# A fused attention and feed-forward kernel: ScalarE's and VectorE's follow-up steps emitted later in their engines' orders

**Profiler page.** How to read it: one execution, slowest core, us unless ns; L and a number is a source line. 1 busy time by engine, 2 the same in 40 slices (tenths; PEclk the granted TensorE clock), 3 DMA queues, 4 the chain that set the end, 5 groups by cost and what they waited for, 6 DMA issues and landing times.

```text
span 4996.8 us, 66262 instructions; the slowest of 8 cores (4974.8 to 4996.8 us)
## 1 busy us (share of the span) xinstructions
PE 4493.4 (90%) x23032; PEld 1647.7 (33%) x23032; DVE 3156.6 (63%) x3186; ACT 2895.6 (58%) x3177; POOL 200.2 (4%) x385
## 2 busy tenths in 40 slices
PE   5899999879998898888999999898999998889997
PEld 2333333223332332223333333233333333334443
DVE  3767766548877777677877777778777773330001
ACT  2667777566666766665566667665666664212121
POOL 0000000000000000000000000000000000000000
PEclk9999999989999999999999999899999999999998
DMA  6433333336655655656666666566666667779896
GB/s 182 129 104 101 103 84 79 78 79 132 125 119 121 120 117 115 127 120 136 141 126 123 127 130 124 127 126 145 123 129 128 125 124 132 141 149 152 147 153 126
DMA packets 180482, 620.99 MB, mean 124 GB/s; under 512 B 17472, under 2 KB 56512, under 8 KB 130240
## 3 DMA queue, kind: packets, MB, share of 16 engines
q0 software_dynamic: 54432, 396.39, 44.3%
q1 hardware_dynamic: 125728, 220.38, 15.3%
HBM read 959.58 MB, written 53.48 MB: 203 GB/s over the span
## 4 chain that ended last, share of the span: by engine, by line
PE 70%; DVE 11%; ACT 10%; issue 5%; DMA 3%; DVEq 0%; ACTq 0%; SPq 0%
PE psF L857 29%; PE psO L450 9%; PE psS L432 8%; PE psF L815 7%; ACT wtil L77 7%; PE psF L326 5%; PE psF L345 4%; PE psF L902 4%; DVE acc L489 2%; DVE tmp L867 2%; DVE rec L520 1%; ACT tmp L77 1%; DVE acc L490 1%; PE psF L456 1%; PE psF L738 1%
## 5 line engine op out<-in xcount | busy, mean ns | idle before, releaser
L77 ACT ACTIVATE wtil<-psS,rk 128x1024 bf16<-128x1024 f32 x2048 | 2150.1, 1110 | 700.9 <-PE psS L432 681.1
L857 PE MATMUL psF<-fb,wring 128*128 128x512 bf16 x8192 | 1903.6, 385 | 15.0 <-ACT fb L77 7.4
L857 PEld LDWEIGHTS psF<-fb,wring 128*128 128x128 bf16 x8192 | 761.1, 99 | 1113.6 <-issue 302.2
L489 DVE TENSOR_TENSOR acc<-acc,wtil 128x1024 f32<-128x1024 f32 x722 | 884.6, 1225 | 132.0 <-ACT wtil L77 59.9
L490 DVE TENSOR_TENSOR acc<-acc,wtil 128x1024 f32<-128x1024 f32 x722 | 884.5, 1225 | 77.7 <-DVE acc L489 3.2
L432 PE MATMUL psS<-qring,kring 64*128 64x512 bf16 x3072 | 504.2, 387 | 253.5 <-ACT wtil L77 252.9
L867 DVE SCALAR_TENSOR_TENSOR tmp<-tmp,psF 128x512 f32<-128x512 f32 x256 | 175.9, 687 | 839.4 <-ACT tmp L77 839.0
L450 PE MATMUL psO<-wtil,vring 128*64 128x512 bf16 x3072 | 490.9, 397 | 6.1 <-ACT wtil L77 5.5
L815 PE MATMUL psF<-ln,wring 128*128 128x512 bf16 x2048 | 464.9, 383 | 16.5 <-DVE tmp L826 16.3
L77 ACT ACTIVATE tmp<-psF,he 128x512 f32<-128x512 f32 x256 | 175.8, 687 | 475.3 <-PE psF L857 473.5
L74 POOL DMA_DIRECT2D wring<-wb x360 | 189.9, 528 | 3823.5 <-PE psS L432 2379.3
(11 more groups left out here) (108 smaller groups left out, 2339.7 us busy)
## 6 DMA issues: line engine op xcount, KB each, us to landing
wring<-wb POOLq DMA_DIRECT2D x360, 1024.0 KB, 9.5
kring<-K_sc SPq DMA_DIRECT2D x192, 256.0 KB, 4.6
vring<-V_sc SPq DMA_DIRECT2D x192, 256.0 KB, 5.8
xrb<-xr SPq DMA_DIRECT2D x64, 512.0 KB, 3.8
xTb<-xT POOLq DMA_DIRECT2D x18, 1024.0 KB, 10.5
K_sc<-kblk SPq DMA_DIRECT2D x16, 1024.0 KB, 5.0
V_sc<-vblk SPq DMA_DIRECT2D x16, 1024.0 KB, 12.4
io<-xT SPq DMA_DIRECT2D x32, 256.0 KB, 5.2
```

What stands on the lines that cost most here:

```text
L77: return self.emit("act", lambda e: e.activation(out, in_, func, **more), waits)
L489: d = E("dve", lambda e: e.tensor_tensor(dst, dst, wt[:, 0:1024], ALU.add), [sig[0]] + self.now("dve"))
L857: i = e.matmul(self.psF[bk][:], wt[:, ic * 128:(ic + 1) * 128], src[:, ic * QT:(ic + 1) * QT], start=(ic == 0), stop=(ic == NCH - 1))
```

**Old kernel.**

- time, median: 4998.83 us
- profiled execution, its own time: 4998.35 us
- its span on the slowest core (the eight: 4974.8 to 4996.8): 4996.8 us
- PE, TensorE matmul, busy: 4493.4 us (90%)
- DVE, VectorE, busy: 3156.6 us (63%)
- ACT, ScalarE, busy: 2895.6 us (58%)
- chain that ended last, share by engine: PE 70%, DVE 11%, ACT 10%, issue 5%, DMA 3%
- mean granted TensorE clock on that core: 0.969

**Reference program.**

```
x [2, 8192, 1024];  LN = layer norm without weights, eps 1e-5;  16 heads of 64
q, k, v = LN(x) @ Wq.T, LN(x) @ Wk.T, LN(x) @ Wv.T
w = sigmoid(q k^T / 8);  w = w / (w.sum(-1) + 1e-6)
x = x + LN((w v) @ Wo.T)
t = LN(x)
h = silu(t @ w1.T * s1) * (t @ w2.T * s2)     # 1024 -> 4096
h = gelu(h @ h1.T * hs1)                      # 4096 -> 4096, exact (erf)
h = gelu(h @ h2.T * hs2)                      # 4096 -> 4096
x = x + LN(h @ w3.T * s3)                     # 4096 -> 1024
```

**Change tried.** Follow-up steps are no longer emitted where their matmul is; `put_off` keeps them, and `tick`, called once per item after the attention batch, emits those that are due. Erf, product and scaling of an h piece come after one, two and three items; the four steps of the attention's normalisation after one to four; the copies of Wo's and w3's results, ScalarE's steps behind the layer norms and the copies behind y after one. The first step of the normalisation that ScalarE took with the row sums in PSUM goes to VectorE. The h and w3 quarters wait only for the eight tiles of h that they read, in place of all 32. At the start, the weights of V are loaded before the first rows for the statistics, each of the four weight folds has its own token and the statistics are emitted between the projections. The last two query projections keep their queries in eight buffers in place of two. The final layer norm adds into its load buffers, four in place of two, and stores from there.

```diff
+
+    def put_off(self, ticks, fn):
+
+        self.steps.append((self.ticks + ticks, fn))
+
+    def tick(self):
+        self.ticks += 1
+        due = [fn for t, fn in self.steps if t <= self.ticks]
+        self.steps = [(t, fn) for t, fn in self.steps if t > self.ticks]
+        for fn in due:
+            fn()
...
+        self.qst8 = [P(f"qst8_{i}", QT, BF16, 12 + i) for i in range(8)]
...
+        toks["wv"] = [self.dma("sy", self.stgB[:, sl], self.wqkv["wv"][:, sl], f"ld_wv{i}")
+                      for i, sl in enumerate(quarter)]
...
-        for t in range(2):
-            self.stats_tile(t)
...
         self.w_ok["wv"] = self.fold(self.stgB, self.wbf["wv"], toks["wv"], 1)
-        for it in items[4:8]:
+        for i, it in enumerate(items[4:8]):
+            self.stats_tile(i)
...
+        toks = []
         for g in range(4):
-            sums = bass.AP(self.psS, o, [[2048, 128], [0, 2], [1, 1024]])
-            pair = lambda t, g=g: bass.AP(t, g * 2 * D, [[NCD * D, 128], [D, 2], [1, D]])
-            d = self.emit("dve", lambda e, sums=sums, pair=pair: e.scalar_tensor_tensor(
-                pair(dst), sums, -1.0 / D, pair(stg), ALU.mult, ALU.add), [last])
-        self.s_free[slot] = [d]
-        return [d]
+            sums = bass.AP(self.psS, o + g * 256, [[2048, 128], [0, NCD], [1, 256]])
+            cols = lambda t, g=g: bass.AP(t, g * 256, [[NCD * D, 128], [D, NCD], [1, 256]])
+            toks.append(self.emit("dve", lambda e, sums=sums, cols=cols: e.scalar_tensor_tensor(
+                cols(dst), sums, -1.0 / D, cols(stg), ALU.mult, ALU.add), [last]))
+        self.s_free[slot] = [toks[-1]]
+        return toks
...
-            t = E("pe", mm, [self.xtok[pos]] + self.w_ok["wk"] + fw)
+            t = E("pe", mm, [self.xtok[pos], self.w_ok["wk"][oc // 2]] + fw)
...
-                i = oc % 2
-                d = E("dve", lambda e: e.tensor_mul(self.qst[i][:], self.psF[bk][:], self.Rb[:]),
+                i = oc % 2 if pos < NBLK else oc
+                dst = (self.qst if pos < NBLK else self.qst8)[i]
+                d = E("dve", lambda e: e.tensor_mul(dst[:], self.psF[bk][:], self.Rb[:]),
                       [t] + self.rb_ok + self.qst_free[i])
-                self.q_st = self.dma("sy", self.Q_sc[b, oc], self.qst[i][:], f"st_q{i}", [d])
-                self.qst_free[i] = [self.q_st]
+                self.qst_free[i] = [self.dma("sy", self.Q_sc[b, oc], dst[:], f"st_q{i}", [d])]
...
-        def first():
-            a = self.act(self.rhi[:], sums, AF.Copy, s_w + self.rh_free)
-            d = E("dve", lambda e: e.tensor_tensor(self.rlo[:], sums, self.rhi[:], ALU.subtract), [a] + self.rh_free)
-            self.acc_w = [a, d]
...
+        st = {}
+
+        def high():
+            st["a"] = self.act(self.rhi[:], sums, AF.Copy, s_w + self.rh_free)
+
+        def low():
+            st["d"] = E("dve", lambda e: e.tensor_tensor(self.rlo[:], sums, self.rhi[:], ALU.subtract),
+                        [st["a"]] + self.rh_free)
+            self.acc_w = [st["a"], st["d"]]
+
+        def total():
+            bk, fw = self.bank()
+
+            def mm(e):
+                for h in range(2):
+                    for s, r in enumerate((self.rhi, self.rlo)):
+                        i = e.matmul(self.psF[bk][h * 64:h * 64 + 64, :], self.onesb[:, 0:64],
+                                     r[:, h * 512:h * 512 + 512], start=(s == 0), stop=(s == 1))
+                return i
+            t = E("pe", mm, [st["a"], st["d"]] + fw)
+            self.rh_free = [t]
+            if more is None:
+                r = E("dve", lambda e: e.tensor_scalar_add(self.rec[:], self.psF[bk][:], EPS_ATT),
+                      [t] + self.rec_free)
+            else:
+                r = E("dve", lambda e: e.scalar_tensor_tensor(self.rec[:], self.psF[bk][:], EPS_ATT, more,
+                                                              ALU.add, ALU.add), [t] + self.rec_free)
+            self.give(bk, [r])
+            st["r"] = r
+
+        def divide():
+            r = E("dve", lambda e: e.reciprocal(self.rec[:], self.rec[:]), [st["r"]])
+            r = E("dve", lambda e: e.tensor_mul(self.obuf[:, hp * QT:(hp + 1) * QT], o_src, self.rec[:]),
+                  [r] + o_w + self.ob_free)
+            self.rec_free = [r]
+            self.otmp_free = [r]
+            self.ob_ok = [r]
+            self.n_norm += 1
+        for k, fn in enumerate((high, low, total, divide)):
+            self.put_off(k + 1, fn)
...
+            self.ln_ok[k] = None
...
+            def rstd():
+                a = self.act(r[:], r[:], AF.Ln, [st["d"]], bias=self.epsl[:, 0:1])
+                a = self.act(r[:], r[:], AF.Exp, [a], scale=-0.5)
+                self.ln_ok[k] = [a, st["d"]]
+            if lag:
+                self.put_off(lag, small)
+            else:
+                small()
+            self.put_off(lag + 1, rstd)
+            load()
...
-            a = self.act(A(oc), self.psF[bk][:], AF.Copy, [t] + self.asq_free)
-            a = self.act(SQ(oc), self.psF[bk][:], AF.Square, [t])
-            self.give(bk, [a])
-            self.a_ok = [a]
+            def out():
+                a = self.act(A(oc), self.psF[bk][:], AF.Copy, [t] + self.asq_free)
+                a = self.act(SQ(oc), self.psF[bk][:], AF.Square, [t])
+                self.give(bk, [a])
+                self.a_ok = [a]
+            self.put_off(1, out)
...
-            a = self.act(self.y1b[:, c * QT:(c + 1) * QT], y, AF.Copy, [d] + self.w12_pe)
-            a = self.act(self.y1sq[c][:], y, AF.Square, [d])
-            self.y_ok = [a]
+
+            def copies():
+                a = self.act(self.y1b[:, c * QT:(c + 1) * QT], y, AF.Copy, [d] + self.w12_pe)
+                a = self.act(self.y1sq[c][:], y, AF.Square, [d])
+                self.y_ok[c] = [a]
+            if c == 0:
+                self.y_ok = {}
+            self.put_off(1, copies)
...
             wt, ww = self.w_use(blk)
             if part == 0:
                 st["bk"], st["fw"] = self.bank()
-                if oc == 0:
-                    st["rdy"] = self.fb1_ok if which == 1 else self.fb2_ok
             bk = st["bk"]
+            rdy = (self.fb1_tok if which == 1 else self.fb2_tok)[part * 8 + 7]
             def mm(e):
                 for ic in range(part * 8, part * 8 + 8):
                     i = e.matmul(self.psF[bk][:], wt[:, ic * 128:(ic + 1) * 128], src[:, ic * QT:(ic + 1) * QT],
                                  start=(ic == 0), stop=(ic == NCH - 1))
                 return i
-            t = E("pe", mm, ww + st["rdy"] + (st["fw"] if part == 0 else []))
+            t = E("pe", mm, ww + rdy + (st["fw"] if part == 0 else []))
             if part < 3:
                 return
             self.w_done(blk)
-            s, sw = self.tslot()
-            u, uw = self.tslot()
-            a = self.act(self.tmp[s][:], self.psF[bk][:], AF.Erf, [t] + sw, scale=he[:, oc:oc + 1])
-            d = E("dve", lambda e: e.scalar_tensor_tensor(self.tmp[u][:], self.tmp[s][:], 1.0, self.psF[bk][:],
-                                                          ALU.add, ALU.mult), [a] + uw)
-            self.t_free[s] = [d]
-            self.give(bk, [d])
-            if which == 1:
-                w = self.fin_w
-            else:
-                w = []
-            a = self.act(dst[:, oc * QT:(oc + 1) * QT], self.tmp[u][:], AF.Copy, [d] + w, scale=hh[:, oc:oc + 1])
-            self.t_free[u] = [a]
-            if which == 1:
-                self.fb2_ok = [a]
-            else:
-                self.fb1_ok = [a]
+            hold = {}
+
+            def erf():
+                s, sw = self.tslot()
+                a = self.act(self.tmp[s][:], self.psF[bk][:], AF.Erf, [t] + sw, scale=he[:, oc:oc + 1])
+                hold["s"], hold["a"] = s, a
+
+            def product():
+                s, (u, uw) = hold["s"], self.tslot()
+                d = E("dve", lambda e: e.scalar_tensor_tensor(self.tmp[u][:], self.tmp[s][:], 1.0, self.psF[bk][:],
+                                                              ALU.add, ALU.mult), [hold["a"]] + uw)
+                self.t_free[s] = [d]
+                self.give(bk, [d])
+                hold["u"], hold["d"] = u, d
+
+            def scaled():
+                u = hold["u"]
+                w = self.fin_w if which == 1 else []
+                a = self.act(dst[:, oc * QT:(oc + 1) * QT], self.tmp[u][:], AF.Copy, [hold["d"]] + w,
+                             scale=hh[:, oc:oc + 1])
+                self.t_free[u] = [a]
+                (self.fb2_tok if which == 1 else self.fb1_tok)[oc] = [a]
+            for k, fn in enumerate((erf, product, scaled)):
+                self.put_off(k + 1, fn)
         for oc in range(NCH):
             for part in range(4):
                 items.append(Item(8, lambda oc=oc, part=part: item(oc, part), (q, base + oc), part == 3))
...
+            rdy = self.fb1_tok[part * 8 + 7]
...
```

(150 more changed lines are left out.)

**Outcome.** New time over old: 0.931, so faster.

The changed kernel takes 4651.7, 4652.3 and 4654.9 us, against 4998.8 us: a ratio of 0.931, 95% interval 0.929 to 0.933, or 346 us less. (Executions in which the cores of a die were clocked down, two of the five of this kernel, are left out here and in all that follows.)

A forecast was written before the change was run, and what follows sets the result against it. TensorE was taken to bound the kernel from 1400 to 4100 us, busy 2442 of 2700 us. Savings of 190 + 35 + 25 + 9 + 10 = 269 us gave about 4730 us, range 4630 to 4860.

The forecast's parts named there:

- The main step: From 1400 to 4100 us: score matmuls wait 209.6 us for sigmoids behind ScalarE's stalled scaling; reordering should nearly remove the stalls.
- A clause of that step: Where attention and feed-forward run together: ScalarE stands 188.2 us in the scaling, waiting for VectorE's product behind its additions.
- The waits: From 1400 to 4100 us: 165 of 209.6 us of score matmuls' waits go, and 25 of 28.8 in the normalisation.
- 190 for waits: From 1400 to 4100 us: sum of the savings counted for score matmuls' waits, 165 us, and the normalisation, 25 us.
- 35 for the clock: From 1400 to 4100 us: granted clock of 0.97 to 0.98 costs some 65 us; fewer interruptions give 35 back.
- the eight query buffers and the moved loads: Eight query buffers and moved loads together: counted for another 10 us.
- the fold's tokens: At the start: finer tokens take the fold's 9.2 us wait.
- the last chain: w3's wait for the last scaling: finer tokens take about 25 of 30.4 us.
- The rival: Held-back steps keep psF banks longer, so TensorE waits for banks; 200 of 209.6 us return, about 4930 us; held unlikely.

**Why the prediction was right, and where its sum fell short.**

The forecast was 4730 us, as the sum of 269 us taken off; the kernel took about 4653, inside the range of 4630 to 4860 and 77 us beyond the sum. The mixed stages are, in what follows, the three stages in which the feed-forward chain of one query tile and the attention of the next run together: 3146.4 us before, 2885.1 after.

**The main step held.** It said that TensorE bounds the mixed stages, that it loses its time in score matmuls that wait for late sigmoids, and that these are late because ScalarE, which takes its instructions in order, stands in the scaling until VectorE's product is there. That is the main cause of the measured outcome. With the scaling alone kept back by three items in the kernel before, and nothing else of the change but the finer tokens (the signals that a reader of h waits for) that this needs, it took about 4815 us in place of 4999: 184 of the 346 us. The score matmuls' waits in the mixed stages went from 251.9 to 125.2 us. What the tokens are worth in the 184 was not measured alone. From the other side, the changed kernel with Erf, product and scaling at their old place took 4839 us, 186 more, and with only the scaling kept back 4681. The Trainium skill states in "PSUM — Partial Sum Buffer", section "Engine vs sequencer instructions", that the queues of ScalarE and VectorE are strict FIFO; the trace before agrees: sigmoids whose scores were ready at 1509.09 us began at 1510.84, behind a scaling that stood 0.89 us.

**A clause of that step was wrong.** It put the product behind VectorE's additions. In the mixed stages before, VectorE stood idle waiting for Erf ahead of 155 products (412.2 us in all), so there no addition delayed them. What ScalarE stands for is then the bare way to VectorE and back, 0.89 us in the piece shown; as an estimate, 155 times 0.89, that is 138 of the 205.5 us that it stood. The additions can account for no more than the rest. It fits with this that moving the scaling alone, with the product left where it was, brought the 184 us.

**The waits were sized well, in part by luck.** Of the 209.6 us that score matmuls waited for sigmoids from 1400 to 4100 us, 165 were counted, or 79%. Over the whole of the mixed stages, which are 446 us longer, the waits fell by 170.3 of 251.9 us, 68%: a smaller share of a longer stretch gave nearly the same number. (Nor were the 209.6 us nearly all of TensorE's 258 us of idleness; they are 81%.) The sigmoids now wait 44.9 us for VectorE's additions in these stages, 12.8 before; what of this reaches the score matmuls was not measured. For the normalisation 25 us were counted; its wait fell by 21.6 (31.8 to 10.2). With the normalisation put back the kernel took 35 us more, but that wait was then 45.3 us, above what it was before the change.

**The sharper statement of the mechanism.** The prediction put the sigmoids' place before Erf and their place before the scaling side by side. The runs part them: with Erf and product at their old place and the scaling late, 27 us were lost; with all three late by one item, one behind the other, 106 us, with ScalarE standing in the scaling 272 us in total. It is the distance between product and scaling that counts most.

**The mis-sized terms.** First, the mixed stages became 261.3 us shorter, where 190 for waits and 35 for the clock were counted: idle time fell by 204.1 us, TensorE's busy time by 57.2 (with 31 matmuls more), and the mean granted clock rose from 0.97 to 0.99. The prediction laid the clock's part to fewer interruptions. The runs do not show this for the waits for sigmoids: with the scaling alone kept back these waits halved and the clock stayed at 0.97; with the h steps at once in the changed kernel they were back at 218.2 us and the clock was 0.98. Over the whole program the median cores of the two dies had 0.970 and 0.972 before, 0.982 in that last run and 0.985 and 0.986 after, so most of the rise came with other parts of the change; with which is open. Nor is all of the 57.2 us the clock's: with the scaling alone kept back the busy time fell by 32.5 us at a clock of 0.97, 20.8 of it on the same 3,048 score matmuls.

Second, the eight query buffers and the moved loads, with 10 us: the first tile became 41.9 us shorter. Two query buffers in the changed kernel cost 17 us, because one store of a query held up VectorE for 24 us. A wait of 21.2 us behind the statistics, which now stand between the projections, is gone as well; the prediction had not read it, and no run has that part alone undone.

Third, the fold's tokens: TensorE's wait for the first folded weights fell from 9.2 to 2.6 us, but the first score matmul came 5.2 us later, at 117.5 in place of 112.3 us. The statistics now stand among the copies of the keys, and waits for these copies went from 4.6 to 11.2 us; the start's mean clock was 0.90 in place of 0.94.

Fourth, the last chain: 25 us were counted for w3's wait of 30.4 us for the last scaling. The 22.9 us of it in the last chain are gone, but 10.8 us come back as a wait of the layer-norm sums for the copies of y; with the waits at w1 and w2 (13.5 to 1.5 us) and at h1's first quarter (6.2 to none) and 18.1 us less busy time the chain became 48.7 us shorter. About 7 us of this are 31 matmuls that the changed order moved into the stage before (31 times 0.22 us, from 593.67 us for 2,745). The parts of the last chain were not tried one by one, nor were the layer norms' late steps and the copies in the mixed stages. As an estimate, some 32 of the 261.3 us there are left to these, after 165.3 for the scaling kept back alone, 26.9 that Erf and product cost at their old places and 37.6 for the normalisation put back, if the parts add up.

**The rival fell.** It held that steps kept back would hold PSUM banks and that TensorE would wait for a bank in place of a sigmoid; its 4930 us also took back 200 us where only 165 had been counted. After the change TensorE waits 2.0 us in all before the 8,192 h matmuls, none of it for the product that gives the bank back; Wo's matmuls wait 1.0 us for it.

**What to carry to other kernels.**

An engine with time to spare can still be late: look for its idle time in front of an instruction that waits for another engine, and for what stands behind that instruction in its order. The other engine need not be late either; here the bare way there and back was most of the standing. A chain that goes from one engine to a second and back is best emitted as single steps, each some items after the one that feeds it; the step back is the one that mattered most here, and it asked for tokens fine enough that no reader waits for the last piece. When waits go, expect TensorE's busy time to fall as well (57.2 us beside 204.1 us of idle time in the mixed stages), but do not lay that to the clock or to one cause before a run has parted them.
